# Splitting only the chosen down matrix, with V ahead of down and a shorter second layer norm

**Trace summary.** How to read it: one execution, slowest core, us unless ns; L and a number is a source line. 1 busy time by engine, 2 the same in 40 slices (tenths; PEclk the granted TensorE clock), 3 DMA queues, 4 the chain that set the end, 5 groups by cost and what they waited for, 6 DMA issues and landing times.

```text
span 99.5 us, 2332 instructions
## 1 busy us (share of the span) xinstructions
PE 90.7 (91%) x723; PEld 81.2 (82%) x723; DVE 73.2 (74%) x224; ACT 64.2 (65%) x177; POOL 49.8 (50%) x87
## 2 busy tenths in 40 slices
PE   5976999999999989988999999999999999996850
PEld 1356898787998889977999999999999988875740
DVE  3529758789579995999299949876985798984170
ACT  3146624926496799797927994797659385465930
POOL 7500482398943986399586809853870017400000
PEclk9999999999999999999999999999999999999996
DMA  2899999999999500002700300030003002023006
GB/s 56 286 300 360 369 349 289 313 327 370 354 347 349 177 10 0 0 3 56 165 0 0 105 0 0 0 112 7 0 8 101 2 0 79 26 77 134 0 7 211
DMA packets 12859, 13.31 MB, mean 134 GB/s; under 512 B 1096, under 2 KB 12400, under 8 KB 12784
## 3 DMA queue, kind: packets, MB, share of 16 engines
q1 hardware_dynamic: 12560, 12.91, 40.8%
q10 hardware_dynamic: 288, 0.26, 0.8%
HBM read 10.53 MB, written 2.10 MB: 127 GB/s over the span
## 4 chain that ended last, share of the span: by engine, by line
PE 67%; DVE 8%; POOL 6%; issue 5%; DMA 5%; ACT 4%; SPq 1%; ACTq 1%; DVEq 0%; POOLq 0%
PE ps_y L721 14%; PE ps_v L721 14%; PE ps_s L721 10%; PE ps_t L721 9%; PE ps_o L721 8%; PE ps_h L721 7%; DMA wv_sb<-in_wv 5%; PE ps_z L806 4%; POOL z L282 2%; POOL nm L273 2%; DVE stats L501 2%; PE ps_s L780 2%; DVE x_sb L579 1%; ACT sq L420 1%; SPq L198 1%
## 5 line engine op out<-in xcount | busy, mean ns | idle before, releaser
L240 POOL TENSOR_TENSOR xs<-xT_sb,xs 128x512 fp32r<-128x512 f32 x7 | 9.1, 1294 | 12.5 <-ACT xs L334 12.5
L721 PE MATMUL ps_v<-wvs,cs 128*128 128x256 f32 x96 | 13.2, 286 | 1.5 <-DVE wvs L497 1.4
L721 PEld LDWEIGHTS ps_v<-wvs,cs 128*128 128x128 f32 x96 | 11.9, 188 | 2.3 <-issue 2.1
L721 PE MATMUL ps_t<-xs,mc 128*128 128x256 f32 x96 | 13.1, 285 | 0.0
L721 PE MATMUL ps_s<-cs,ts 128*128 128x128 f32 (+1 forms) x96 | 12.9, 280 | 0.0
L579 DVE SCALAR_TENSOR_TENSOR x_sb<-ps_o,rinv,x_sb 128x256 f32<-128x256 f32 x15 | 6.6, 479 | 7.8 <-PE ps_o L721 7.7
L501 DVE BATCH_NORM_STATS2 stats<-x_sb 128x6 f32<-128x256 f32 x32 | 12.0, 416 | 0.4
L721 PEld LDWEIGHTS ps_t<-xs,mc 128*128 128x128 f32 x96 | 12.1, 189 | 0.2
L721 PEld LDWEIGHTS ps_s<-cs,ts 128*128 128x128 f32 x96 | 12.2, 191 | 0.0
L721 PE MATMUL ps_y<-wbs,zs 128*128 128x256 f32 x78 | 11.2, 290 | 0.0
L363 ACT ACTIVATE prob<-ps_s,nmax,rs 128x128 f32<-128x128 f32 x8 | 3.7, 457 | 11.7 <-DVE nmax L529 11.7
(11 more groups left out here) (129 smaller groups left out, 212.5 us busy)
## 6 DMA issues: line engine op xcount, KB each, us to landing
cT_sb<-in_ctxT SPq DMA_DIRECT2D x8, 256.0 KB, 6.7
xT_sb<-in_xT SPq DMA_DIRECT2D x8, 256.0 KB, 6.5
x_sb<-in_x SPq DMA_DIRECT2D x8, 256.0 KB, 6.7
cw_sb<-in_conv_wT SPq DMA_DIRECT2D x4, 512.0 KB, 6.1
out<-x_sb SPq DMA_DIRECT2D x7, 256.0 KB, 2.2
up_sb<-in_up_aug SPq DMA_DIRECT2D x2, 260.0 KB, 3.8
dw_sb<-in_down_w SPq DMA_DIRECT2D x1, 512.0 KB, 7.3
ua<-ua SPq DMA_DIRECT2D x1, 512.0 KB, 4.2
```

The lines of the kernel that those rows point to most:

```text
L240: g.tensor_tensor(lo, src, raw(hi), ALU.subtract).then_inc(done, 1)
L721: return t.matmul(dst, lhsT, rhs, start=start, stop=stop, skip_group_check=True)
```

**Timings so far.**

| | before |
|---|---|
| median of 3 runs, us | 100.8 (100.66 to 101.0) |
| profiled execution, its own time, us | 101.32 |
| its span, us | 99.5 |
| TensorE matmul busy | 90.7 us (91%) |
| VectorE busy | 73.2 us (74%) |
| ScalarE busy | 64.2 us (65%) |
| GpSimd busy | 49.8 us (50%) |
| mean granted TensorE clock | 0.991 |

**Computes.**

```python
x = x + attention(layernorm(x), ctx, ctx)            # causal, 256 queries x 256 keys
z = layernorm(x)
base = z @ base_W.T + base_b
losses = (m2 @ inv_var.T - 2 * m1 @ (mu * inv_var).T + const) / D    # m1, m2: means of z, z*z over rows
idx = argmin(losses)                                  # one expert for each batch
h = relu(z @ down_W[idx] + down_b[idx])               # 256 -> 64
y = (h @ up_W[idx].T + up_b[idx]) @ conv_W[idx].T + conv_b[idx]
x = x + base + y
```

**Modification.** The tile dws with both parts of all 8 down matrices is gone. For each batch ScalarE now writes the high part of the chosen matrix straight from the fp32 weights, and GpSimd (VectorE for the last two batches) subtracts it to give the low part. The second layer norm computes (x - mean) * scale in one operation, without the product nm2 of negative mean and scale. On TensorE V goes ahead of down in the loop; in the tail, base and expert of earlier batches go ahead of attention, and down behind it. Some operations of ScalarE and VectorE change places.

```diff
@@ -83,7 +83,6 @@
         mc = [sb(f"mc{h}", [P, KD, D], f32r) for h in (HI, LO)]
         wvs = [sb(f"wvs{h}", [P, KD, D], f32r) for h in (HI, LO)]
         wbs = [sb(f"wbs{h}", [P, KD, D], f32r) for h in (HI, LO)]
-        dws = sb("dws", [P, E, 2, KD, R], f32r)
         u_f = sb("u_f", [P, 2, 2, D])
         ua = sb("ua", [P, E, D], f32r)
         ub = sb("ub", [P, E, D], f32r)
@@ -114,7 +113,6 @@
         mom2 = sb("mom2", [P, B, QT, 2])
         var2 = sb("var2", [P, QT])
         negm = sb("negm", [P, QT])
-        nm2 = sb("nm2", [P, B, QT])
         rs2 = sb("rs2", [P, B, QT])
         z = sb("z", [P, QT, D])
         zs = sb("zs", [P, 2, 2, KD, S], f32r)
@@ -156,17 +154,21 @@
         stored = sem("stored")
 
         names = ("warm_ok id0 id_ok idh0 idh_ok mask0 mask_ok pow_ok ones_ok hone_ok bd_ok bias0 bias8_ok bias_ok "
-                 "wq_summed wqc_ok mc_ready mc_hi mc_lo wv_hi wv_lo wb_hi wb_lo dw_hi dw_lo "
+                 "wq_summed wqc_ok mc_ready mc_hi mc_lo wv_hi wv_lo wb_hi wb_lo "
                  "sg2_ok iv_ok muiv_ok tab_ok lossc_ready lossc_ok u_ready u_sum u_hi u_lo u_row u_twice "
 
                  "x_hi x0_lo x_lo c_hi c_lo t_ready t_hi t_lo v_ready v_hi v_lo st1_ok mom1_ok var1_ok rs1_ok "
                  "s_ready max_ok nmax_ok exp_ok pt_ready pt_hi pt_lo o_ready rinv_ok x2_ok st2_ok mom2_ok "
-                 "var2_ok negm_ok rs2_ok nm2_ok z_ok z_ready z_hi z_sq z_lo l_ready nloss_ok best_ok pick_ok dsel_ok "
+                 "var2_ok negm_ok rs2_ok z_ok z_ready z_hi z_sq z_lo l_ready nloss_ok best_ok pick_ok dsel_hi dsel_lo dsel_lo_last "
                  "h_ready h_hi relu_ok hb_ok h_lo y_ready fin_ok").split()
         q = {n: sem(n) for n in names}
 
         def raw(ap):
             return ap.bitcast(f32)
+
+        def down_twice(e):
+
+            return dw_sb[:, bass.ds(e, 1), :, :].rearrange("p e k (a r) -> p (e k) a r", a=1).broadcast_to((P, KD, 2, R))
 
         block = ctx.enter_context(nc.Block())
 
@@ -261,26 +263,31 @@
                 pool.wait_ge(q["mom2_ok"], QT * (b + 1))
                 if b >= 1:
                     pool.wait_ge(q["rs2_ok"], b)
-                    pool.wait_ge(q["nm2_ok"], b)
+                    pool.wait_ge(q["z_ok"], QT * b)
                 g.tensor_scalar(var2[:, :], mom2[:, b, :, 1], 1.0, EPS, ALU.mult, ALU.add).then_inc(q["var2_ok"], 1)
                 if b < B - 1:
                     g.tensor_scalar(negm[:, :], mom2[:, b, :, 0], -1.0, 0.0, ALU.mult, ALU.add).then_inc(q["negm_ok"], 1)
                 pool.wait_ge(q["var2_ok"], b + 1)
                 g.tensor_tensor(rs2[:, b, :], var2[:, :], half_neg[:, :], ALU.pow).then_inc(q["rs2_ok"], 1)
-                if b < B - 1:
-                    pool.wait_ge(q["rs2_ok"], b + 1)
-                    pool.wait_ge(q["negm_ok"], b + 1)
-                    g.tensor_tensor(nm2[:, b, :], negm[:, :], rs2[:, b, :], ALU.mult).then_inc(q["nm2_ok"], 1)
 
             def normalize(b):
 
-                pool.wait_ge(q["nm2_ok"], b + 1)
+                pool.wait_ge(q["negm_ok"], b + 1)
+                pool.wait_ge(q["rs2_ok"], b + 1)
                 pool.wait_ge(q["x2_ok"], QT * (b + 1))
                 if b >= 1:
                     pool.wait_ge(q["z_ready"], b)
                 for t in range(QT):
-                    g.tensor_scalar(z[:, t, :], x2[:, b, t, :], rs2[:, b, t:t + 1], nm2[:, b, t:t + 1],
-                                    ALU.mult, ALU.add).then_inc(q["z_ok"], 1)
+                    g.tensor_scalar(z[:, t, :], x2[:, b, t, :], negm[:, t:t + 1], rs2[:, b, t:t + 1],
+                                    ALU.add, ALU.mult).then_inc(q["z_ok"], 1)
+
+            def select_down_lo(b):
+
+                pool.wait_ge(q["pick_ok"], b + 1)
+                e = pool.value_load(pick[0:1, b, 0:1], min_val=0, max_val=E - 1)
+                pool.wait_ge(q["dsel_hi"], b + 1)
+                g.tensor_tensor(dsel[:, b % 2, LO, :, :, :], down_twice(e), raw(dsel[:, b % 2, HI, :, :, :]),
+                                ALU.subtract).then_inc(q["dsel_lo"], 1)
 
 
             g.memset(half_neg[:, :], -0.5).then_inc(q["pow_ok"], 1)
@@ -311,6 +318,8 @@
                 if i >= 1:
                     rstd2(i - 1)
                     normalize(i - 1)
+                if i >= 2:
+                    select_down_lo(i - 2)
                 if i in (2, 3):
                     c_lo(i + 1)
                 rstd1(i + 1)
@@ -322,6 +331,7 @@
                     pool.wait_ge(q["wb_hi"], 1)
                     sub_lo(wbs[LO][:, :, :], wb_sb[:, :, :], wbs[HI][:, :, :], q["wb_lo"])
             L = B - 1
+            select_down_lo(L - 2)
             rstd2(L - 1)
             normalize(L - 1)
             rstd2(L)
@@ -379,13 +389,11 @@
             def select_down(b, e):
 
                 if b == 0:
-                    act.wait_ge(q["dw_lo"], 1)
+                    act.wait_ge(down_in, 16)
                     act.wait_ge(q["bd_ok"], 32)
                 if b >= 2:
                     act.wait_ge(q["h_ready"], b - 1)
-                src = raw(dws[:, bass.ds(e, 1), :, :, :]).rearrange("p e h k (a r) -> p (e h k) a r", a=1)
-                dst = dsel[:, b % 2, :, :, :, :].rearrange("p h k a r -> p (h k) a r")
-                a.activation(dst, src.broadcast_to((P, 2 * KD, 2, R)), ACT.Copy).then_inc(q["dsel_ok"], 1)
+                copy_hi(dsel[:, b % 2, HI, :, :, :], down_twice(e), q["dsel_hi"])
 
             def relu(b, e):
 
@@ -450,16 +458,13 @@
                     z_hi(i - 1)
                 if i < 2:
                     x_hi(i + 2)
-                if i == 1:
-                    act.wait_ge(down_in, 16)
-                    copy_hi(dws[:, :, HI, :, :], dw_sb[:, :, :, :], q["dw_hi"])
-                if i >= 2:
-                    relu(i - 2, e)
-                if i >= 1:
-                    z_squares(i - 1)
                 if i == 2:
                     u_hi(2)
                     u_hi(3)
+                if i >= 1:
+                    z_squares(i - 1)
+                if i >= 2:
+                    relu(i - 2, e)
                 if i + 2 < B:
                     c_hi(i + 2)
                 if i >= 1:
@@ -537,6 +542,13 @@
                 for t in range(QT):
                     v.tensor_scalar(z[:, t, :], x2[:, b, t, :], mom2[:, b, t, 0:1], rs2[:, b, t:t + 1],
                                     ALU.subtract, ALU.mult).then_inc(q["z_ok"], 1)
+
+            def select_down_lo(b):
+
+                dve.wait_ge(q["pick_ok"], b + 1)
+                e = dve.value_load(pick[0:1, b, 0:1], min_val=0, max_val=E - 1)
+                dve.wait_ge(q["dsel_hi"], b + 1)
+                sub_lo(dsel[:, b % 2, LO, :, :, :], down_twice(e), dsel[:, b % 2, HI, :, :, :], q["dsel_lo_last"])
 
             def c_lo(b):
                 dve.wait_ge(q["c_hi"], b + 1)
@@ -664,6 +676,8 @@
                     fold_sum(0)
                 if i >= 1:
                     z_lo(i - 1)
+                if i == 2:
+                    fold_lo(2)
                 residual(i)
                 if i < B - 2:
                     moments2(i)
@@ -679,15 +693,12 @@
                 else:
                     argmin(i - 1)
                     if i == 1:
-                        dve.wait_ge(q["dw_hi"], 1)
-                        sub_lo(dws[:, :, LO, :, :], dw_sb[:, :, :, :], dws[:, :, HI, :, :], q["dw_lo"])
                         fold_sum(2)
                         fold_sum(3)
-                    if i == 2:
-                        fold_lo(2)
-                        fold_lo(3)
                     if i < B - 2:
                         v_lo(i + 1)
+                    if i == 2:
+                        fold_lo(3)
                 if i >= 2:
                     h_lo(i - 2)
                 if 1 <= i and i + 2 < B:
@@ -696,8 +707,8 @@
             L = B - 1
             moments2(L - 1)
             v_lo(L)
+            finish(L - 4)
             pt_lo(L)
-            finish(L - 4)
             residual(L)
             moments2(L)
             h_lo(L - 2)
@@ -707,7 +718,9 @@
             finish(L - 2)
             z_lo(L)
             argmin(L - 1)
+            select_down_lo(L - 1)
             argmin(L)
+            select_down_lo(L)
             h_lo(L - 1)
             h_lo(L)
             finish(L - 1)
@@ -847,7 +860,10 @@
 
             def down(b):
 
-                pe.wait_ge(q["dsel_ok"], b + 1)
+                if b < B - 2:
+                    pe.wait_ge(q["dsel_lo"], b + 1)
+                else:
+                    pe.wait_ge(q["dsel_lo_last"], b - (B - 3))
                 pe.wait_ge(q["nloss_ok"], b + 1)
                 if b == B - 1:
                     pe.wait_ge(q["z_sq"], KD * B)
@@ -911,13 +927,13 @@
                 transpose_p(i)
                 if i >= 1:
                     transpose_z(i - 1)
-                if i >= 2:
-                    down(i - 2)
                 if i == 0:
                     fold(0, (1,))
                     fold(1, (0,))
                 else:
```

(8 more changed lines are left out.)

**Predicted.** The prediction took TensorE, busy 90.7 of 99.5 us, to bound the kernel. It added 0 us before the tail, 0.85 us around the last attention and 0.8 us for the last chosen matrices to 100.8, giving 102.4 us, range 101.0 to 103.5.

**Effect.** Change in run time: +4.7%.

| | before | after |
|---|---|---|
| median, us | 100.82 (100.66 to 101.0, 4 runs) | 106.08 (105.3 to 107.86, 4 runs) |
| ratio | 1 | 1.047 (95% interval 1.039 to 1.054) |
| profiled execution, its own time / span, us | 101.32 / 99.5 | 107.86 / 106.1 |
| matmul busy, us | 90.7 | 91.3 |

What follows compares the result with a forecast made beforehand.

Steps and rivals of the forecast that it cites:

- What bounds the kernel: Whole kernel: TensorE bounds it, busy for 90.7 of 99.5 us, so what counts is which of its waits close or open.
- Leaving out the product of mean and scale brings z about 1.2 us earlier, against waits of 1.1 us: Middle stages: without nm, z comes about 1.2 us earlier, against TensorE waits for z of 1.1 us in all.
- The earlier z and GpSimd's new subtraction nearly cancel, 0 us before the tail: Middle stages: GpSimd's subtraction, about 0.65 us before the context's low part, offsets the earlier z; about 0 us net.
- Around the last attention 0.85 us: After the last attention: later down and finish ahead of probabilities' low part slip z by 1.2 us; 0.85 us reaches TensorE.
- The last two chosen matrices 0.8 us: Tail: copy plus dependent VectorE subtraction, with the first subtraction ahead of the last argmin, moves last relus about 0.8 us.
- Sum: Whole kernel: 100.8 + 0 + 0.85 + 0.8 = 102.4 us.
- The way to a faster kernel: Whole kernel: subtraction hides behind V, z waits close (1.1 us), tail loses about 0.6 us: 100.3 us; chance of faster 0.12.

**Why the prediction was wrong: right on which way, far too small.**

The kernel got slower, as forecast, but by 4.7% (106.08 against 100.82 us in the medians, 105.68 without the one execution whose clock fell) where 1.6% was forecast (102.4 us, at most 103.5 us). The main cause is the new order of the tail. TensorE does base and expert of older batches ahead of the last attention. Base can start only when finish, an addition on VectorE, is done, 1.49 us later, and then base and expert still take 1.47 us. Down, now behind attention, sends its three relus ahead of z's high part. With the tail's old order alone put back, the kernel took 103.5 us, 2.2% above before instead of 4.7%. The times counted from the first V below are starts in a trace less the start of the first product for V in it; V is the attention's value matrix.

- **What bounds the kernel.** TensorE with 90.7 us of work in 99.5 us. Right: the work after is 91.3 us, 0.6 us more with the clock lower for a part of it, and the loss is in waits.
- **Leaving out the product of mean and scale brings z about 1.2 us earlier, against waits of 1.1 us.** Near in size: z was done 1.17 us earlier in stage 2 of the changed kernel (33.98 against 35.15 us), and with the product alone left out of the kernel before, the time was 1.0% less by its ratio (0.986 to 0.994; 99.97 us). The 1.14 us of that product were time behind a VectorE subtraction of 1.19 us. Where that subtraction stays, z takes over most of the delay (1.97 us for two operations instead of 1.10), but it starts earlier.
- **The earlier z and GpSimd's new subtraction nearly cancel, 0 us before the tail.** This step failed. Counted from the first V, attention of batch 6 is 1.36 us late (68.85 against 67.49 us). The product gives -0.75 us (66.74 us with it alone left out). V ahead of down, with the operations that change places beside it, costs 1.14 us: with the split for each batch undone it stands at 67.88 us. The split adds 0.97 us. The subtraction was sized about right, 0.74 us against an estimate of 0.65, and it was seen that down no longer covers V's wait. But the sum compared only when V starts, which hardly changed (36.33 against 36.46 us), and left out that down's 0.7 us of matmuls now still have to be done behind it. Most of both costs hangs on one order on GpSimd: with the context's low part, for which V waits, done ahead of the new subtraction and all else as changed, attention of batch 6 stood at 67.11 us, which gives back 1.74 of the 2.11 us. Of the 0.37 us left, 0.3 is a wait for z in stage 5.
- **Around the last attention 0.85 us.** This is the step that failed most. From there to the last losses the tail loses 0.84 us (8.77 against 7.93), and the relus ahead of z's high part were named rightly. But up to the last attention it loses another 1.69 us (8.38 against 6.69 us between the last two attentions), 2.53 us in all, and this was put at nothing. Finish, the addition of batch 3's result to x, was counted only as 0.68 us ahead of the probabilities' low part. Left out was that base, now ahead of attention, waits for finish by its semaphore, and that its work and the expert's then stand ahead of attention: the probabilities were ready at 84.57 us and attention began at 85.71. With base and expert put back behind attention, and finish behind the low part, TensorE still stood for 1.25 us there and the kernel took 104.58 us (3.6% above before); so the delay was 0.24 us more of waiting and 1.47 us of work. With only down put back ahead, base had no wait and attention was as late (8.35 us behind the one before): 105.48 us (4.4%). With both it was 103.5 us.
- **The last two chosen matrices 0.8 us.** Right in mechanism, small in size. From the last losses to the last down it is 3.64 us instead of 2.35, 1.29 us more. The copy and the subtraction took 0.42 us each, against estimates of 0.38 and 0.42. What was mis-sized is the delay of the last argmin: it stands behind a subtraction on VectorE that itself waits for ScalarE's copy, and starts 1.34 us behind the last losses instead of 0.39, 0.95 us later. From the copy's start to down it is 1.03 us instead of 0.68, the other 0.35 us.
- **Sum.** The traces give -0.75 + 1.14 + 0.97 + 1.69 + 0.84 + 1.29 = 5.2 us against 1.65 forecast. The medians differ by 4.9 us without the execution whose clock fell. The way to a faster kernel, GpSimd's subtraction hidden behind V, did not come about: V waited 2.4 us for the context's low part in two stages.

How much of the loss is the split for each batch is not settled to better than a factor of two. With all 8 matrices split at once again the kernel took 104.63 us, 1.4% of the time less by ratios with intervals of 0.8 and 0.3 points to either side; the traces say 0.97 + 1.29 = 2.3 us. The tail's order is 2.5% by ratios with the same intervals. Base and expert were not tried behind attention with finish still ahead of the probabilities' low part, so what that one swap on VectorE costs is not told apart.

**What to carry to other kernels.**

An operation that fills a wait is worth its own length: moving it behind the waiting one leaves the wait's end where it is and adds the operation to it, so follow the moved operation as well as the one that goes ahead. When work is pulled ahead of the operation that feeds the end of the kernel, read every wait of what is pulled, and add its work: base carried a wait on another engine's addition, and when that wait ended its 1.47 us with the expert stood ahead of an attention that was nearly ready. When an operation comes earlier, what feeds it must come first on its own engine too: V ahead of down cost little once the context's low part stood ahead of the new subtraction. And a small product on a shared chain can be worth more than its 0.19 us; leaving it out alone took 1.0% off the time.

**What the runs showed of the hardware.**

- **GpSimd stands still beside VectorE's two-input operations in SBUF.** In the kernel before, the product of 128 x 2 elements took 0.19 us alone and 1.14 us beside a subtraction of 1.19 us with both inputs in SBUF; without it, z took 0.87 us longer in its place:

```profile
32.69 1.19 DVE L497 TENSOR_TENSOR dws<-dw_sb,dws 128x1024 fp32r<-128x1024 f32 x1
```

The Trainium skill, page "SBUF — State Buffer", section "Who interferes with whom", says that a VectorE instruction with two SBUF inputs contends with a GpSimd instruction that reads SBUF, and that the pair of ports they share is an exclusive lock. The trace agrees for a GpSimd operation that comes second: the product began 0.12 us behind the subtraction and ended right behind it, at 33.95 against 33.88 us.

- **It goes the other way too.** After the change VectorE's subtraction into ub took 1.81 us where GpSimd's into xs of 1.29 us ran from 37.29 us; elsewhere in that trace the same took 0.71 us. By that section the order of issue decides which of the two is blocked, and the trace agrees:

```profile
37.29 1.29 POOL L242 TENSOR_TENSOR xs<-xT_sb,xs 128x512 fp32r<-128x512 f32 x1
37.32 1.81 DVE L502 TENSOR_TENSOR ub<-u_f,ua 65x512 fp32r<-65x512 f32 x1
```

- **The granted clock fell after one short hole.** In the profiled execution of the changed kernel, TensorE stood for 1.49 us ahead of base, having been busy before, and from 86 to 88 us the clock was at 1.2 GHz. Six matmuls of the last attention took 1.48 us there and 0.87 us at 2.4 GHz. That the hole was the reason is not shown: the three other executions of the same kernel kept a clock of 0.998 or more, and so did the stretch behind the same wait (1.5 us) with the context's low part done first. With only down put back ahead, the clock fell at another place, from 97 us on, behind a wait of 1.20 us. The fall is a risk of about 1.3 us by the estimate from these traces, not a certain cost.
